# Clamp on GpSimd, a maximum in two pieces and a gate folded into W_out, in a gated recurrence with a mixture of experts

### Which function is being tuned?

```python
h = layernorm(x) * (1 + ca) + sa
x = x + ga * attn(h)
h = layernorm(x) * (1 + cb) + sb
x = x + gb * ffn(h)

def attn(x):                       # D = 128, H = 8 heads of M = 16
    h = rmsnorm(x) * norm_w
    v = h @ W_v.T                                  # (T, H, M)
    gates = softmax((h @ W_a.T).reshape(T, H, M, M + 1))
    a0, A = gates[..., 0], gates[..., 1:]
    state_t = A_t @ state_{t-1} + a0_t * v_t        # 512 steps
    return x + states @ W_out.T

def ffn(x):                        # 8 experts, top 4, I = 256
    combine = softmax over the 4 largest of x @ router.T + bias, else 0
    gate, up = split(x @ gate_up[e] + bias)
    act = (clip(up, -7, 7) + 1) * min(gate, 7) * sigmoid(1.702 * min(gate, 7))
    return sum over e of combine[e] * (act @ down[e] + bias)
```

### What does the change do?

The up half's clamp goes from VectorE to GpSimd, with the same operation. The maximum over the seventeen logits of chunk 0 is taken in one pass over twelve of them (`early_max`), one over five (`late_max`) and a merge. `ga` is multiplied into the columns of W_out (`wog`) and into the residual that TensorE adds, and x is added to that residual beforehand (`fold_gate`, `fold_input`); the projection's bank then holds the new residual, from which VectorE takes the statistics and ScalarE makes a copy (`xn_out`). Three multiplies whose result nobody reads stand at TensorE's start, the copy `nws` and some logits and modulation passes change places, the banks of the ring are numbered anew, and the order of VectorE's, ScalarE's, GpSimd's and TensorE's instructions is laid out anew.

```diff
+EARLY = 12
+            def clamp_up(m, e):                       # in GpSimd's program
+                k = m * E + e
+                pool.wait_ge(up_ok, k + 1)
+                nc.gpsimd.tensor_scalar(up[:, k % NB, :], up[:, k % NB, :], 1.0 + LIMIT, 1.0 - LIMIT, ALU.min, ALU.max
+                                        ).then_inc(clamp_ok, 1)
...
             second_rstd(0)
             router_exp(0)
+            clamp_up(0, 0)
+            clamp_up(0, 1)
+            clamp_up(0, 2)
+            clamp_up(0, 3)
+            clamp_up(0, 4)
             second_rstd(1)
+            clamp_up(0, 5)
+            clamp_up(0, 6)
             router_exp(1)
+            clamp_up(0, 7)
...
+            def xn_out(m):                            # ScalarE
+                act.wait_ge(st2_ok, m + 1)
+                nc.scalar.activation(xn[:, m, :], misc(0), ACT.Copy).then_inc(xn_ok, 1)
...
+            def early_max():                          # VectorE
+                dve.wait_ge(first_ps, EARLY // 4)
+                nc.vector.tensor_reduce(nmax[:, 0:P], lg_ps[:, 0:EARLY, :].rearrange("p j t -> p t j"), AX_X, ALU.max
+                                        ).then_inc(part_max, 1)
+            def late_max():
+                dve.wait_ge(first_ps, NQ)
+                nc.vector.tensor_reduce(omax[:, :], lg_ps[:, EARLY:M1, :].rearrange("p j t -> p t j"), AX_X, ALU.max
+                                        ).then_inc(part_max, 1)
+                dve.wait_ge(part_max, 2)
+                nc.vector.tensor_tensor(nmax[:, 0:P], nmax[:, 0:P], omax[:, :], ALU.max).then_inc(nmax_ok, 2)
...
+            def fold_gate():
+                dve.wait_ge(sign_step, 4)
+                dve.wait_ge(in_wo, 16)
+                nc.vector.tensor_tensor(wog[:, :], wo[:, :], mod[:, 2, :], ALU.mult).then_inc(fold, 1)
+                dve.wait_ge(ms_ok, NCH)
+                nc.vector.tensor_tensor(hm[:, :, :], hh[:, :, :], row(2, NCH), ALU.mult).then_inc(fold, 1)
+            def fold_input():
+                dve.wait_ge(fold, 2)
+                nc.vector.tensor_tensor(hh[:, :, :], hm[:, :, :], x_sb[:, :, :], ALU.add).then_inc(fold, 1)
-            def gated_out(m):
-                nc.vector.tensor_tensor(go[:, :], misc(0), mod[:, 2, :], ALU.mult).then_inc(go_ok, 1)
-            def new_residual(m):
-                nc.vector.tensor_tensor(xn[:, m, :], go[:, :], x_sb[:, m, :], ALU.add).then_inc(xn_ok, 1)
             def second_stats(m):
-                dve.wait_ge(xn_ok, m + 1)
-                nc.vector.bn_stats(st2[:, :], xn[:, m, :]).then_inc(st2_ok, 1)
+                dve.wait_ge(o_ps, m + 1)
+                nc.vector.bn_stats(st2[:, :], misc(0)).then_inc(st2_ok, 1)
...
-                nc.tensor.matmul(misc(0), yt[:, m * P:(m + 1) * P], wo[:, :], start=True, stop=False)
+                nc.tensor.matmul(misc(0), yt[:, m * P:(m + 1) * P], wog[:, :], start=True, stop=False)
                 nc.tensor.matmul(misc(0), ident, hh[:, m, :], start=False, stop=True).then_inc(o_ps, 1)
...
+            for _ in range(WARM):                     # WARM = 3
+                nc.tensor.matmul(ps[:, 2 * BANK:2 * BANK + 2 * D], c_bc[:, :], wmod[:, 0:2 * D], start=True, stop=True)
```

### What did one profiled run look like?

How to read it: one execution, slowest core, us unless ns; L and a number is a source line. 1 busy time by engine, 2 the same in 40 slices (tenths; PEclk the granted TensorE clock), 3 DMA queues, 4 the chain that set the end, 5 groups by cost and what they waited for, 6 DMA issues and landing times. The chain is left out here.

```text
span 178.4 us, 9625 instructions; the slowest of 8 cores (175.1 to 178.4 us)
## 1 busy us (share of the span) xinstructions
PE 138.3 (78%) x4128; PEld 126.6 (71%) x4128; DVE 146.9 (82%) x465; ACT 100.7 (56%) x283; POOL 34.4 (19%) x91
## 2 busy tenths in 40 slices
PE   0269867685579879669798964998899399999992
PEld 0169766564579778669798954987779298879891
DVE  1452999999999999687878958699999995998683
ACT  3151686999565683943253231886558156595770
POOL 1232004004101714021314101202300220023000
PEclk9999999798555555555555555699999957999997
DMA  4940000002127665631122110000000000000000
GB/s 92 213 142 0 0 4 2 0 4 67 36 38 214 201 178 152 179 124 64 63 81 76 64 62 0 0 0 6 0 0 15 4 2 0 6 10 4 15 2 15
DMA packets 8385, 9.51 MB, mean 53 GB/s; under 512 B 1576, under 2 KB 6320, under 8 KB 8368
## 3 DMA queue, kind: packets, MB, share of 16 engines
q1 hardware_dynamic: 7936, 9.24, 18.4%
q10 hardware_dynamic: 432, 0.07, 0.2%
HBM read 5.14 MB, written 0.26 MB: 30 GB/s over the span
## 5 line engine op out<-in xcount | busy, mean ns | idle before, releaser
L1367 PE MATMUL ps<-left_factors,turned 32*32 32x17 f32 x3584 | 53.0, 209 | 13.3 <-PEq L1363 11.5
L1367 PEld LDWEIGHTS ps<-left_factors,turned 32*32 32x32 f32 x3584 | 51.1, 147 | 15.4 <-issue 15.2
L1409 PE MATMUL ps<-h2t,gu_sb 128*128 128x128 f32 x256 | 36.8, 300 | 0.0
L1409 PEld LDWEIGHTS ps<-h2t,gu_sb 128*128 128x128 f32 x256 | 34.4, 213 | 0.6 <-ACT sg L551 0.2
L547 ACT ACTIVATE up<-ps,bgu 128x128 f32<-128x128 f32 x64 | 20.3, 374 | 15.8 <-PE ps L1409 8.6
L507 ACT ACTIVATE left_factors<-ps 128x136 f32<-128x136 f32 x48 | 13.2, 284 | 24.0 <-PE ps L1367 24.0
L1421 PE MATMUL ps<-dn_sb,hid 128*128 128x128 f32 x128 | 21.4, 299 | 3.7 <-DVE hid L943 3.4
L355 POOL TENSOR_TENSOR left_factors<-left_factors,u_sb 128x8 f32<-128x8 f32 x48 | 14.0, 296 | 45.5 <-ACT left_factors L507 45.4
L1421 PEld LDWEIGHTS ps<-dn_sb,hid 128*128 128x128 f32 x128 | 17.3, 199 | 6.9 <-DVE hid L943 5.9
L551 ACT ACTIVATE sg<-ps,bgu 128x128 f32<-128x128 f32 x64 | 20.5, 385 | 0.0
L817 DVE STREAM_TRANSPOSE turned<-pad 128x1024 f32<-128x1024 f32 (+1 forms) x16 | 17.6, 1098 | 3.2 <-PE ps L1367 3.2
(11 more groups left out here) (101 smaller groups left out, 179.3 us busy)
## 6 DMA issues: line engine op xcount, KB each, us to landing
path<-left_factors SPq DMA_DIRECT2D x28, 136.0 KB, 2.1
gu_sb<-gu SPq DMA_DIRECT2D x8, 256.0 KB, 3.7
wl_sb<-wl SPq DMA_DIRECT2D x3, 384.0 KB, 7.9
dn_sb<-dn SPq DMA_DIRECT2D x4, 256.0 KB
sg<-wmod SPq DMA_DIRECT2D x1, 256.0 KB, 8.6
out<-res SPq DMA_DIRECT2D x4, 64.0 KB, 1.6
x_sb<-x SPq DMA_DIRECT2D x1, 192.0 KB, 4.5
sg<-wmod SPq DMA_DIRECT2D x1, 128.0 KB, 3.2
```

Of the source, the lines that this page charges most:

```text
L1367: last = nc.tensor.matmul(step_bank(half)[rows, c, :], turned[rows, slot, half * RUNS + c, :], left[rows, slot, half, c, :], start=True, s ...
L1409: last = nc.tensor.matmul(bank[:, q * P:(q + 1) * P], gu[:, e, q * P:(q + 1) * P], h2t[:, m % 2, :], start=True, stop=True)
```

### How long did it take before?

| | |
|---|---|
| time, median of three runs | 181.19 us (180.15 to 181.24) |
| profiled execution | 180.14 us |
| its span on the core shown | 178.4 us |
| TensorE busy | 138.3 us (78%) |
| VectorE busy | 146.9 us (82%) |
| ScalarE busy | 100.7 us (56%) |
| GpSimd busy | 34.4 us (19%) |

### What was expected?

VectorE's chain bounds the head, TensorE's scan steps and residual wait the middle, VectorE with TensorE close behind the expert stretch. 1.2 - 0.3 + 1.0 + 2.0 = 3.9 us takes 181.2 to 177.3 us, range 174.2 to 180.6.

### Did it help?

Change in run time: -4.0%.

The kernel after took 173.92 us (173.63 to 176.93) against 181.22 us for the one before: a ratio of 0.960 (95% interval 0.956 to 0.965), 7.3 us by the medians. The 176.93 us is an execution in which half of the cores ran at a lower granted clock (0.68 to 0.72, the others 0.78), and the ratio leaves it out.

The account below looks back on a forecast made before the run.

Parts of the forecast that it names:

- The head: Before the scan: reading twelve of seventeen logits early shortens VectorE's chain by 1.5 us, of which 1.2 us counted.
- The fold's extra work in the scan: Scan steps, VectorE fully busy at first: the folded gate adds about 1.8 us of VectorE work, 0.3 us lost.
- The chain behind the scan: TensorE's wait for the normalised residual: two 0.28 us passes and scan passes between them go, about 1.0 us at chunk 0.
- The expert stretch: Clamps and eight residual passes leave VectorE; TensorE close behind, so 1.5 us kept plus 0.5 at the end, 2.0 saved.
- A clamp on GpSimd: Expert stretch: 0.4 to 1.0 us each, mostly hidden behind ScalarE's silu pass, but not behind the 1.68 us power.
- The rival: GpSimd's queue: clamps well over 1 us, with power passes, starve the down projections, some 184 us; chance of slower 0.07.

### Why the gain was forecast right in sign and little more than half in size

The main cause: VectorE paces the expert stretch, the 66 us from the first gate-and-up multiply to the end, and the change takes 32 clamps and 8 residual passes from it. By the lengths of their records these are 11.2 us (40 of 0.28 us). The record of one VectorE pass overlaps that of the next, so VectorE's busy time fell by less: on a core whose clock fell only once and briefly, from 57.2 us of a stretch of 66.1 us to 50.5 of 63.0. With the clamp put back on VectorE in the new kernel the stretch took 65.85 us (VectorE busy 55.6, the whole kernel 176.5 us), with the fold undone 64.9 (busy 52.3, 176.0 us), with both undone 67.7 (busy 57.2, 179.3 us), and 62.95 as changed (173.9 us). So there the clamp's move is worth 2.8 to 2.9 us with or without the fold, and the fold 1.8 to 1.95 us with or without the clamp, while the new order of the engines without them, the new bank numbers with it, costs 1.6 us: 66.1 + 1.6 - 4.75 = 62.95. The clamps that were put back stand one instruction ahead of their products, and the residual passes next to the statistics; another placing might move the 1.6 us.

- **The head, forecast to start the scan 1.2 us earlier.** The first step came 1.0 us earlier on the mean core, and 1.4 us earlier by the means of all four profiles with the old head (37.2 to 37.9 us) and all four with the new one (36.1 to 36.5). The last five columns took 0.81 us (0.7 estimated) and the merge 0.29, and the maxima were complete 1.6 us earlier (1.4 estimated). This step held; what the other pieces of the head are worth was not tried apart.
- **The fold's extra work in the scan, forecast at 0.3 us lost.** The scan stretch grew by 0.3 us, but that agreement is partly luck: it is 0.6 us longer than in the new kernel with the fold undone, whose scan stretch is 0.2 us shorter than the old one for a reason that no run shows. The last step ended at 104.2 us, not at 112 as the forecast had it; no term of its sum hangs on that.
- **The chain behind the scan, forecast at 1.0 us saved.** It fell by 1.4 us, from 6.0 to 4.6. With the fold undone it was 5.3, so the fold gives 0.7. The other 0.7 came with the new order: a 1.14 us pass of VectorE (`fill_terms`) no longer stands between statistics and normalisation; on core 0 of the old kernel the normalisation stood behind it for 0.65 us (its factor was ready at 107.76 us, the pass began at 108.41). The forecast saw only the two passes and the scan links between them.
- **The expert stretch, forecast at 2.0 us saved: this step failed.** It gained 3.2 us on a core with one short fall of the clock, and 5.2 us between the slowest cores of the two kernels. The forecast let only 3.5 us of the passes count, those from 120 to 140 us where VectorE was busy 19.3 of 20 us. From 140 to 160 us it took TensorE, 18.5 of 20 us busy, for the engine close behind, and kept 1.5 of the 3.5 us for that reason, with 0.5 at the end. Measured by taking them back, the two parts of the relief are worth 4.75 us in that stretch. Two readings were wrong. The row from 140 to 160 us was that of the slowest core, whose VectorE was busy 17.2 us; on the six cores without a long or second fall of the clock VectorE was busy 18.8 to 19.3 of 20 us there too, as on core 0:

```profile
140.00:160.00 20.00, 18.56 (x129) 16.75 (x129) 19.25 (x86) 12.53 (x45) 2.73 (x3) 0.91 0.02 5
```

  And the granted clock in that row of the slowest core was 0.83: part of TensorE's busy time was the lower of the two clock levels, 1.2 GHz, at which eight records of gate-and-up multiplies took 1.92 us against 1.06 at 2.4 GHz. With eight useless multiplies in the gaps of the old kernel the clock stayed at 1.00 and TensorE was busy 17.6 us there on core 0 in place of 18.6, but the stretch took 66.1 us as before. So TensorE did not hold it. After the change TensorE had more records (141 against 117) in fewer busy microseconds (17.4 against 18.5) from 140 to 160 us.
- **The slowest core, which the forecast took for any core.** Two of the eight cores had a longer or a second fall of the clock and an expert stretch 2.1 us longer; the slowest core was one of them. After the change all eight lie within 0.2 us in that stretch, and the spread of the spans falls from 3.3 to 1.4 us. With the clamp put back, or with the fold undone, all eight stay within 0.1 us; with both undone three cores are 1.1 to 1.3 us longer. The six cores without the longer fall gained between 4.3 and 6.5 us in span, so the fall of the clock is the smaller part. With the useless multiplies in the gaps the old kernel took 179.0 us, a ratio of 0.993 (0.987 to 0.998). The Trainium skill, page "TensorE: Matmul & The Clock Gate", section "Part 1: The HAM clock gate (the "warmup" mystery)", says that the clock follows how busy the array has been; the filled gap agrees with it (1.00 in place of 0.83).
- **A clamp on GpSimd, forecast at 0.4 to 1.0 us and mostly hidden.** It took 0.40 us as a rule (0.47 in the mean), and no product waited for one in the changed kernel. This step held.
- **The rival, slower by clamps starved in GpSimd's in-order queue.** It did not come in the change, yet it was real: with the clamps moved alone, in the order in which VectorE had them, the kernel took 186.2 us, because GpSimd stood 4.83 us in a wait for the statistics of chunk 1 with ready clamps behind it. It needed no clamp above 1 us, as the forecast had supposed, only a place behind the wrong wait. The same clamps in the order in which their inputs come took 179.3 us.

What stays open is why the clamp's move is worth 1.1 us in the expert stretch in the old order and 2.9 in the new. The old order kept the 1.14 us pass between statistics and normalisation of chunk 2, and TensorE's wait with it; that this is the reason is argued, not shown. The fold was not tried in the old order.

### What carries over to other kernels?

Before you say that the next engine stands close behind the one you relieve, read its granted clock in the same stretch, and the same stretch on a core that is not the slowest: TensorE's 18.5 of 20 us held time at the low clock, and VectorE's 17.2 us were 19.2 on most other cores. Where work goes to another engine that runs its program in order, put it by the time its input is ready and not behind a wait for something later: here that place made 6.8 us of difference with the same 32 passes. And judge relief and order together: with the relief the new order was 3.2 us shorter in the expert stretch than the old kernel, without it 1.6 us longer.

### What did the runs show of the hardware that was not expected?

- A GpSimd clamp of 128x256 fp32 takes 0.40 us, but some take 0.9 to 1.3 us. One of them, with VectorE's rows around it, in the kernel after:

```profile
135.49 1.15 DVE L922 TENSOR_TENSOR terms<-path,chosen 128x952 f32<-128x952 f32 x1
136.56 0.39 DVE L895 CUSTOM_DVE_ANT_0 prod<-whole,states,u_sb 128x34 f32<-128x34 f32 x1
```

```profile
135.85 1.05 POOL L374 TENSOR_SCALAR up<-up 128x256 f32<-128x256 f32 x1 [0.67 <-ACT up L593]
```

  The clamp starts inside a VectorE multiply with two inputs and ends at 136.90 us, some 0.3 us behind it (135.49 + 1.15 = 136.64), and the next VectorE pass takes 0.39 us where it mostly takes 0.25. It looks as if the two engines take turns; no run here tried it apart. The Trainium skill, page "SBUF — State Buffer", section "SBUF: two separate sides", says that VectorE with two SBUF inputs and a GpSimd instruction that reads SBUF hold a shared port pair by turns, each for its whole instruction; this row agrees. All clamps together took 15.0 us against 32 x 0.40 = 12.8. With the clamps on GpSimd and not on VectorE some small VectorE passes were longer too: the four of the router's weights (`rsl<-rleft,rex`) took 0.34 us each and not 0.16.
- A fall of the granted clock to 0.50 for about 3.4 us cost the kernel nothing, since VectorE set the pace through it (the expert stretch took 66.1 us with it, and 66.1 us with useless multiplies that kept the clock up); one of 6.8 us at the same place went with a stretch 2.1 us longer.
